# Edge passes of a graph network: feature loads and stores in turn, one load of local ends, no bounds checks on slot numbers

## The edit

SyncE's order in a stage becomes: index and local ends of stage u + 1; then, five times, the features of one pair and the store of one pair (first the last pair of stage u - 2, then pairs 0 to 3 of stage u - 1). The two tile numbers of a pair are read by one call into two registers. The local ends of both halves come by one transfer, each partition's five rows as one piece of 1,280 B, instead of two transfers of five pieces of 256 B to a partition. The checks of the bounds of tile and window numbers go, on SyncE, TensorE and ScalarE.

```diff
--- before.py
+++ after.py
@@ -188,25 +188,26 @@
     def column(self, u, i, p):
         return u * G + i * PAIRS + p
 
-    def tile_of(self, sp, u, i, p):
-        col = self.column(u, i, p)
-        col = slice(col, col + 1) if isinstance(u, int) else ds(col, 1)
-        return sp.value_load(self.k["slots"][0:1, 0, col], min_val=0, max_val=T - 1)
+    def columns(self, u):
+        return slice(u * G, (u + 1) * G) if isinstance(u, int) else ds(u * G, G)
+
+    def tiles_of(self, u, p):
+
+        return self.nc.values_load_multi_w_load_instructions(
+            self.k["slots"][0:1, 0, self.columns(u)].rearrange("o (i q) -> o i q", i=2)[:, :, p],
+            engines=(mybir.EngineType.SP,), min_val=0, max_val=T - 1,
+            skip_runtime_bounds_check_because="slot_rows counts at most T begins, less one, and not below 0")[1]
 
     def rows_of_nodes(self, sp, u, par):
-        for i in range(2):
-            lo = self.column(u, i, 0)
-            rows = self.tables["local"][lo:lo + PAIRS] if isinstance(u, int) else self.tables["local"][ds(lo, PAIRS)]
-            sp.dma_start(self.drow[i * WIN:(i + 1) * WIN, par], rows[None].to_broadcast([WIN, PAIRS, P])
-                         ).then_inc(self.s_dr[par], 16)
+        rows = self.tables["local"][self.columns(u)].rearrange("(i q) e -> i (q e)", i=2)
+        sp.dma_start(self.drow[:, par].rearrange("p q e -> p (q e)"),
+                     rows[:, None].to_broadcast([2, WIN, PAIRS * P])).then_inc(self.s_dr[par], 16)
 
     def index(self, sp, u, par):
-        col = slice(u * G, (u + 1) * G) if isinstance(u, int) else ds(u * G, G)
-        sp.dma_start(self.si[:, par], self.k["src_col"][:, col]).then_inc(self.s_index[par], 16)
+        sp.dma_start(self.si[:, par], self.k["src_col"][:, self.columns(u)]).then_inc(self.s_index[par], 16)
 
     def features(self, sp, u, par, p):
-        for i in range(2):
-            t = self.tile_of(sp, u, i, p)
+        for i, t in enumerate(self.tiles_of(u, p)):
             sp.dma_start(self.ft[:, par, i, p],
                          self.a["ft"][ds(t, 1)].rearrange("o r c e -> r (o c) e")).then_inc(self.s_ft[par][p], 16)
 
@@ -834,7 +835,9 @@
         def window_of(eng, u, i, p):
             col = column(u, i, p)
             col = slice(col, col + 1) if isinstance(u, int) else ds(col, 1)
-            return eng.value_load(k["slots"][0:1, 1, col], min_val=0, max_val=NW - 1)
+            return nc.values_load_multi_w_load_instructions(
+                k["slots"][0:1, 1, col], engines=(eng,), min_val=0, max_val=NW - 1,
+                skip_runtime_bounds_check_because="a slot less its tile is at least 0 and below NW by slot_rows")[1][0]
 
         def group(ap, u):
             return ap[:, u * G:(u + 1) * G] if isinstance(u, int) else ap[:, ds(u * G, G)]
@@ -853,23 +856,18 @@
 
                     sp.wait_ge(s_ee, u * PAIRS)
                 if has_a and not is_last(u):
-                    load_next(u, par)
-                if has_c and not early(u, 2):
-                    for p in range(PAIRS - 2, PAIRS):
-                        store(u - 2, par, p)
-                if has_c:
-                    for p in range(PAIRS - 2):
-                        store(u - 1, 1 - par, p)
-
-            def load_next(u, par):
-                loads.index(sp, u + 1, 1 - par)
-                loads.rows_of_nodes(sp, u + 1, 1 - par)
+                    loads.index(sp, u + 1, 1 - par)
+                    loads.rows_of_nodes(sp, u + 1, 1 - par)
                 for p in range(PAIRS):
-                    loads.features(sp, u + 1, 1 - par, p)
+                    if has_a and not is_last(u):
+                        loads.features(sp, u + 1, 1 - par, p)
+                    if has_c and p:
+                        store(u - 1, 1 - par, p - 1)
+                    elif has_c and not early(u, 2):
+                        store(u - 2, par, PAIRS - 1)
 
             stages(sp, stage)
-            for p in range(PAIRS - 2, PAIRS):
-                store(HALVES - 1, 1, p)
+            store(HALVES - 1, 1, PAIRS - 1)
             for i in range(2):
                 sp.wait_ge(s_st[i], 16 * PAIRS * (HALVES // 2))
 
@@ -953,7 +951,7 @@
                 if isinstance(u, int) and u == 0:
                     for p in range(2):
                         features(0, 0, 0, p)
-                    queries(0, 0, 0, window_of(te, 0, 0, 0))
+                    queries(0, 0, 0, window_of(mybir.EngineType.PE, 0, 0, 0))
                 if has_c:
                     turn_maxima(u)
                 for p in range(PAIRS):
@@ -962,9 +960,9 @@
                     elif has_a and not is_last(u):
                         features(u + 1, 1 - par, half2 + par, p + 2 - PAIRS)
                     if has_a and p + 1 < PAIRS:
-                        queries(u, par, p + 1, window_of(te, u, 0, p + 1))
+                        queries(u, par, p + 1, window_of(mybir.EngineType.PE, u, 0, p + 1))
                     elif has_a and not is_last(u):
-                        window = window_of(te, u + 1, 0, 0)
+                        window = window_of(mybir.EngineType.PE, u + 1, 0, 0)
                         turn_logits(u, par)
                         queries(u + 1, 1 - par, 0, window)
                     elif has_a:
@@ -999,7 +997,7 @@
             def odd_queries(u, p):
 
                 pair = u * PAIRS + p
-                window = window_of(act, u, 1, p)
+                window = window_of(mybir.EngineType.Activation, u, 1, p)
                 if not isinstance(u, int) or pair >= PAIRS:
                     wait_alone(act, s_q, pair - (PAIRS - 1), s_apassed)
                 nc.scalar.copy(q_odd[half_rows(1), p], k["q"][half_rows(1), ds(window, 1)].rearrange("p o d -> p (o d)")
@@ -1097,7 +1095,7 @@
 
             def turned_hot(u, par, use):
 
-                v.wait_ge(s_dr[par], use * 32)
+                v.wait_ge(s_dr[par], use * 16)
                 nc.vector.tensor_scalar(hotT[:, par], drow[:, par], k["own_n"][:, 0:1], None, ALU.is_equal
                                         ).then_inc(s_hotT, 1)
```

## The program it belongs to

```python
q, k, v = (x @ Wq + bq), (x @ Wk + bk), (x @ Wv + bv)      # reshaped to (n, H, C)
e = (edge_attr @ We).reshape(-1, H, C)                       # 194 features to 256
kj = k[src] + e
vj = v[src] + e
logits = jnp.einsum('ehc,ehc->eh', q[dst], kj) / np.sqrt(C)
m = jax.ops.segment_max(logits, dst, num_segments=n)
ex = jnp.exp(logits - m[dst])
denom = jax.ops.segment_sum(ex, dst, num_segments=n)
a = ex / (denom[dst] + 1e-16)
agg = jax.ops.segment_sum(vj * a[:, :, None], dst, num_segments=n)
return agg.reshape(n, H * C) + x @ Ws + bs
```

## The kernel as it stood

| what | value |
|---|---|
| time, median of 3 | 2314.47 us (2313.47 to 2319.22) |
| the profiled execution, its time and span | 2311.24 us, span 2309.1 us |
| TensorE busy | 1974.4 us (86%) |
| VectorE busy | 1647.8 us (71%) |
| ScalarE busy | 1409.6 us (61%) |
| GpSimd busy | 1234.7 us (53%) |
| packets of all queues | 346,240, of them 66,943 under 512 B |
| queue of gathers (q0) | 87,648 packets, 237.00 MB, 38.1% of sixteen engines' span |
| queue of SyncE's loads and stores (q1) | 257,726 packets, 238.12 MB, 32.7% of sixteen engines' span |

### Its profile

How to read it: one execution, slowest core, us unless ns; L and a number is a source line. 1 busy time by engine, 2 the same in 40 slices (tenths; PEclk the granted TensorE clock), 3 DMA queues, 4 the chain that set the end, 5 groups by cost and what they waited for, 6 DMA issues and landing times. The chain is left out here.

```text
span 2309.1 us, 52666 instructions
## 1 busy us (share of the span) xinstructions
PE 1974.4 (86%) x9157; PEld 1205.0 (52%) x9158; DVE 1647.8 (71%) x2878; ACT 1409.6 (61%) x5010; POOL 1234.7 (53%) x1271
## 2 busy tenths in 40 slices
PE   5889999999999995677999999999999842489886
PEld 2356555555655552333565555555565522456664
DVE  7678888887887885586888888888888728622221
ACT  1238887887888885122688888888788826211111
POOL 4256655655665562364666656666565427055554
PEclk9999999999999997699999999999999955599998
DMA  5668888888888884565888888888888666523332
GB/s 172 171 213 253 254 253 251 251 250 250 257 250 247 256 253 140 184 184 146 257 258 258 251 258 249 250 259 252 244 260 255 212 193 155 168 48 52 54 52 36
DMA packets 346240, 476.53 MB, mean 206 GB/s; under 512 B 66943, under 2 KB 279399, under 8 KB 346186
## 3 DMA queue, kind: packets, MB, share of 16 engines
q0 software_dynamic: 87648, 237.00, 38.1%
q1 hardware_dynamic: 257726, 238.12, 32.7%
q10 hardware_dynamic: 812, 0.83, 0.1%
HBM read 399.50 MB, written 94.38 MB: 214 GB/s over the span
## 5 line engine op out<-in xcount | busy, mean ns | idle before, releaser
L888 POOL DMA_INDIRECT e_work<-kv_table,e_si x880 | 899.9, 1023 | 597.3 <-PE e_ps_s L934 324.8
L907 PE MATMUL e_ps_e<-e_we,e_ft 112*128 112x256 f32 x3520 | 886.3, 395 | 63.3 <-DMA e_ft<-in_ft 37.0
L987 ACT ACTIVATE e_work<-e_work 128x64 f32<-128x64 f32 x3520 | 888.4, 335 | 11.3
L907 PEld LDWEIGHTS e_ps_e<-e_we,e_ft 112*128 112x128 f32 x3520 | 639.2, 191 | 285.6 <-issue 148.0
L1044 DVE TENSOR_TENSOR e_work<-e_work,e_ps_e 128x1024 f32<-128x1024 f32 x440 | 533.9, 1213 | 44.4 <-DMA e_work<-kv_table,e_si 42.9
L1055 DVE TENSOR_TENSOR e_prod<-e_work,e_ps_q 128x512 f32<-128x512 f32 x440 | 297.9, 677 | 95.1 <-issue 93.8
L919 PE MATMUL e_ps_q<-q,e_hotT 64*128 x880 | 306.7, 429 | 15.5 <-issue 13.4
L1005 ACT COPY e_q_odd<-q 64x256 f32 x440 | 176.8, 402 | 220.6 <-issue 190.2
L934 PE MATMUL e_ps_s<-e_work,e_seg 128*64 128x264 f32 x1760 | 300.3, 420 | 11.7 <-issue 11.7
L922 PE MATMUL e_ps_q<-e_q_odd,e_hotT 64*128 64x256 f32 x880 | 306.9, 429 | 0.0
L1062 DVE TENSOR_REDUCE e_lg<-e_prod 128x8 f32<-128x512 f32 x440 | 299.3, 680 | 3.0
(11 more groups left out here) (259 smaller groups left out, 1668.1 us busy)
## 6 DMA issues: line engine op xcount, KB each, us to landing
e_ft<-in_ft SPq DMA_DIRECT2D x880, 112.0 KB
partials<-e_res SPq DMA_DIRECT2D x440, 132.0 KB
e_drow<-local_dst SPq DMA_DIRECT2D x176, 80.0 KB
e_work<-kv_table,e_si POOLq DMA_INDIRECT x880
kv_table<-first_outs SPq DMA_DIRECT2D x25, 256.0 KB
kv_table<-middle_outs SPq DMA_DIRECT2D x25, 256.0 KB
w<-in_w1x SPq DMA_DIRECT2D x8, 512.0 KB, 10.3
w<-in_w2x SPq DMA_DIRECT2D x8, 512.0 KB, 9.6
```

Source lines behind the costliest of these rows:

```text
L888: nc.gpsimd.indirect_dma_start(work[:, par, i, p, KAT:SLOT], None, tables["kv"], bass.IndirectOffsetOnAxis(si[:, par, g:g + 1], 0), bounds ...
L907: mm = nc.tensor.matmul(ps_e[:, pair_slot(par, p), i], ft[:, par, i, p, c], we[:, c], start=(c == 0), stop=(c == 1))
L987: mul = nc.scalar.activation(row[:, h * HW:h * HW + C], row[:, VAT + h * C:VAT + (h + 1) * C], ACT.Copy, scale=row[:, h * HW + C:(h + 1) * ...
```

## On the chip

Slower: a run takes 13.1% more time than it did.

The changed kernel took 2619.8 us (median of 4, 2604.51 to 2631.98) against 2316.84 us of the kernel before in the same comparison: a ratio of 1.1305, 95% interval 1.1232 to 1.1378. That is slower by 13%, where 2260 us and a faster kernel were forecast.

What follows compares the result with a forecast made beforehand. TensorE was taken as the bound, 16.08 us a stage against a mean of 17.1, leaving 90 us of stalls over 88 stages; some 60% of that, 55 us, comes off, giving 2260 us, range 2232 to 2300.

Steps and rivals of the forecast that it cites:

- the sum: Edge passes: some 60% of 90 us of stalls, 55 us, comes off: two thirds of VectorE's wait, little of features and gathers.
- a way to the other side: Ends' single load on fewer engines 1 us later, or late feature loads: 0.5 us a stage, 2358 us; slower 0.06.
- TensorE bounds the stage, at 16.08 us when nothing holds it up, so at most 90 us can be had: Edge passes, 88 stages: mean 17.1 us, stalls about 1.0 us each; no SyncE reordering gives back more than 90 us.
- Dropped checks shorten register work that mostly hides behind TensorE: Bounds checks of tile and window numbers: dropping them shortens register work mostly hidden behind TensorE; no separate size given.
- The new order takes most of 55 us off, by one store instead of five ahead of the ends: SyncE's queue: one store instead of five shortly before the ends, cutting VectorE's 86.6 us wait by two thirds.
- Feature loads paced by the stores still come in time: SyncE's feature loads: about 3.15 us apart, some 9 us before TensorE reads them, so should not be late.
- 640 pieces of 256 B become 128 of 1,280 B: Load of the ends: 512 fewer packets at 47 ns, at most 1.5 us of each stage's transfers.

## Looking back

### Why the prediction was wrong

**The main cause: the single load of the local ends (for each edge, which node of its window it ends at) runs on two transfer engines instead of sixteen.** The step of the prediction that failed is the size of this term: it stood outside the sum, as a way to the other side worth 0.5 us a stage, and it measured 4.1 us a stage. The load's source has the pattern 2 halves x 64 copies x 640 elements. Its 128 pieces of 1,280 B then start in pairs, 52 ns apart, and need 5.6 us from first to last instead of 2.2 us. Below, this is the narrow load, and the two loads of before are the wide ones. With the two loads of 64 partitions put back, and nothing else, the changed kernel took 2262.2 us instead of 2619.8 us. With one load again, but a source whose only slow dimension is a broadcast of 128 (it leaves out the ends of the odd tiles, at the same bytes and pieces), it took 2262.7 us; so the spread is the cause, not the one transfer. The Trainium skill states this rule in "DMA: Bandwidth & Descriptors", section "Why a DMA increments its semaphore by 16 and not by 1": the number of engines is the largest up to 16 that divides the slowest dimension, not of size 1, of both patterns, and each engine used writes one completion. By that rule two loads of 64 partitions write 16 + 16 completions and the single one 2; the traces agree, with 30 packets of 4 B fewer in each of 88 stages (2,640 in the whole run), and with 16 fewer, not 30, for the single load with the broadcast of 128.

**Where the 303 us come from.** From kernel to kernel: reading a pair's two tile numbers at once and leaving out the checks (the shorter reads below) took 55 us off (2317.3 to 2262.0). The narrow load, with SyncE's old order of all loads and then the stores, put 117 us on (2379.3), and the new order, loads and stores in turn, under the narrow load another 241 us (2619.8). Under wide loads the new order is worth nothing: 2262.2 against 2262.0 us.

**How one transfer hurts in two ways.** Under the old order the ends were issued 0.67 us (median) before VectorE's first scan of a stage and came in time (5.6 us of waiting in all), but the wait for the gathers rose from 62.9 to 201.1 us. The transfer records show it: a gather took 4.71 us from issue to its last completion where it took 4.06 us with the wide loads (medians), and those that ran beside the ends took 5.16 us, the others 4.29 us. The records hold 16 completions for each gather (7,040 for the 440 of a pass), and two engines had 64 pieces of 52 ns, 3.3 us, of the ends' work. That it is these two which hold a gather up is argued, as the records name no engine. Under the new order the last store of a stage waits for one pair's sums later, the ends behind it go out 3.11 us after the scan (median), and VectorE waits 299.2 us for them, 3.65 us each of 82 times. This wait is one long piece: TensorE stood still behind VectorE for 189.5 / 78 = 2.4 us at a time, against 76.5 / 92 = 0.8 us under the old order.

**The clock took some 40% of the 358 us.** Behind such a stop of 2.24 us the second eight feature matmuls took 3.78 us instead of 1.99. TensorE was busy for 2113.2 us with the narrow load and for 1965.5 us with the wide ones, with the same 9157 matmuls: 148 us more, at the lower clock. The other 210 us are waiting. By the clock's records, 27 of 86 whole stages of the changed kernel had no spell at the half clock and lasted 18.2 us on average, 59 had one and lasted 21.2 us; of these 3.0 us more, 2.4 us were longer work of TensorE and 0.6 us longer stops. With the wide loads the mean stage lasted 16.4 us. With the old order and the narrow load the granted clock was 1.00 between 300 and 800 us, and TensorE was busy for 1985.4 us, not 2113.2. The Trainium skill, "TensorE: Matmul & The Clock Gate", section "HAM oscillation — how this bites in real kernels", tells of a kernel whose TensorE waits for a transfer in every tile and begins the next at the lower clock; the trace agrees in kind, with 0.80 granted in a stage of 25.1 us.

Point by point:

- *TensorE bounds the stage, at 16.08 us when nothing holds it up, so at most 90 us can be had.* The floor was right: without the narrow load the mean stage is 16.4 us. But TensorE did not set the 17.1 us of the kernel before. SyncE (the engine that issues these transfers) did: between 300 and 800 us it waited 0.2 us in all, and its index, ends, ten features and five stores followed each other in 17.3 us. The waits of VectorE for the ends, and of TensorE for features, were what a full SyncE looks like from the other engines. The Trainium skill, "Perfetto Trace Analysis", section "What "DMA-bound" means", names a case of this kind: the issuing engine's sequencer track is solid with transfers. The trace agrees in part: SyncE hardly waited, but its DMA instructions took 191 of these 500 us, and reads and register work between them another 189 us.
- *Dropped checks shorten register work that mostly hides behind TensorE.* This step failed. With SyncE's reads alone changed the kernel took 2267.0 us, 48 us less than before; that is nearly all the gain there is. A pair's two feature loads fell from 2.2 to 1.5 us of SyncE's time. A read of one number took 269 ns, with 152 ns of register work and 18 ns for its check behind it; a read of two took 466 ns and had neither. How much of this is the check and how much the joint read was not measured apart.
- *The new order takes most of 55 us off, by one store instead of five ahead of the ends.* It failed: with the wide loads and the shorter reads the new and the old order took 2262.2 and 2262.0 us. Against the kernel before, the new order with wide loads did issue the ends earlier (3.2 us behind VectorE's first scan of a stage instead of 4.1, medians), and VectorE's wait for them fell from 86.6 to 26.1 us. But the shorter reads alone bring them to 0.3 us ahead of the scan, with no wait left, and beside them the new order issues the ends later. What it is worth beside the checked reads no run shows. That 2262 us came out close to the forecast of 2260 is chance: the sum was right for a cause that is not there.
- *Feature loads paced by the stores still come in time.* Right with the wide loads: TensorE's wait for features was 0.2 us in all, against 37.0 us before. In the changed kernel it was 22.9 us, too little to matter.
- *640 pieces of 256 B become 128 of 1,280 B.* A misreading of the source code: the pieces were joined before. Of the 66,943 packets under 512 B on the page, some 48,000 were completions of 4 B, and the rest other small transfers.
- *The single load is spread over fewer engines and lands late: 0.5 us a stage, 2358 us.* The right mechanism, named as the strongest way to the other side, but mis-sized: 358 / 88 = 4.1 us a stage. It was left out of the 0.5 us that the pieces queue on two engines at 52 ns each, that the gathers come later too, and that TensorE's clock falls when it is stopped for 2 us in a stage. Under the old order and the old reads, where the ends were not issued late, this load alone cost 51 us (2368.2 against 2317.3), close to the 44 us that the prediction allowed for it.

### What to carry to other kernels

Before two loads are joined into one, write down the outermost dimension of both access patterns as the merged instruction carries it: a leading dimension of 2 left this load to two of sixteen engines. Add up a DMA-issuing engine's instructions over one stage, register work between them included, and look at its own waits; an engine that never waits can be the bound even if the page gives it no busy time. And price a late tile by the length of the stop that it makes on TensorE, since here the longer stops cost 210 us in waiting and 148 us more in clock.

### What the runs showed of the hardware

- Pieces of 1,280 B of the load on two engines started in pairs 52 ns apart at its beginning and took 55 ns each (median); all 128, among gathers, took 5.6 us from first to last start.
- In place of two loads of 64 partitions, one load with a broadcast of 128 wrote 16 packets of 4 B fewer in a stage, and one load with a leading dimension of 2 wrote 30 fewer. The first kept up to 18 pieces in flight, the second at most 4.
- A load confined to two engines slowed the gathers of another queue: VectorE's wait for them went from 42.9 to 159.6 us in the kernel before, and from 62.9 to 201.1 us with the shorter reads, with the same bytes moved; there a gather took 4.71 us instead of 4.06 us from issue to last completion (medians).
- An unchecked read of a pair's two tile numbers, which lie five apart in their row of the table, took SyncE 466 ns, against 2 x (269 + 152 + 18) = 878 ns for two checked ones. Ten feature loads with their reads went from 10.87 to 7.26 us.
- A stop of TensorE of 2.24 us was followed by a fall of the granted clock to half: 2.30 us for the first eight matmuls behind it, 3.78 us for the next eight, 1.99 us at the full clock.
